# Weight blocks ahead of the token tiles, and a new order of DVE's work, in the prologue of a fused attention and feed-forward kernel

## The chip, the cores and the metric

The kernel runs on the 8 cores of one Trainium2 chip, each core on one of the 8 elements of the batch, with no traffic between the cores. The metric is the device time in microseconds (us) of the slowest core. Shown times are of one core (core 2 is the slowest of the profiled execution) unless a row says otherwise.

## The reference

Input x is 8 x 2048 x 1024 in float32. The layer norms x, adds an attention and a feed-forward branch, and the residual:

```python
xn = _layernorm(x, axis=-1)
x = x + attn(xn, Wq, bq, Wk, bk, Wv, bv) + ffn(xn, ...)
# attn: q = xn @ Wq + bq; k = xn @ Wk + bk; v = xn @ Wv + bv
#       scores = q @ k.T / 32, causal; one softmax over the whole score matrix; w @ v
# ffn:  h = layernorm(xn) * ln_gamma + ln_beta; w1, w2 dequantised from int32 codes in groups of 128
#       y = silu(h @ w1 + fc1_bias); z = y @ w2 + fc2_bias; residual xn + 0.5 * z
```

## The kernel before, in words

Five instruction streams are written out in order, one for each engine: TensorE (PE), ScalarE (ACT), VectorE (DVE), GpSimd (POOL) and SyncE (SP, which issues all DMAs into one queue). They wait for each other by semaphores. Each engine works its stream strictly in order, so an instruction that waits holds all that stand behind it. Behind the prologue, the streams follow a table of due times; the change touches only the prologue, which is written out by hand at the end of each `prog_` function.

The scores are computed as xn N xn.T, with N = Wk Wq.T (transposed layouts), so the prologue first multiplies the two weight matrices. Each comes in eight blocks of 128 rows (`ec`, block 0 to 7, 512 KB each for q and k; block 0 in halves). bf16 matmuls are done in pairs of a high and a low half: ACT's `w_hi(ec)` writes the bf16 high halves of both blocks (WQT[0], WKT[0]), DVE's `w_lo(ec)` the rests (WQT[1], WKT[1]), and TensorE does 21 matmuls for each block (7 tiles t of N, three products of halves), one block after the other, into seven PSUM banks. Tiles 7 to 15 of N follow with all eight blocks each. ACT's `n_hi(t)` and DVE's `n_lo(t)` split the finished tiles of N into halves.

Meanwhile the statistics of the layer norm are made for the last 512 tokens (chunk c = 3), which are the first to be worked on: four tiles of 128 tokens (`xnat(u)` loads them, u = 0 to 3) go through DVE's `bn(u)`. `stats(0, s)`, s = 0 to 14, is a chain of small steps on DVE, which needs ACT's `sqrt(0)` ahead of step 2 and `sqrt(1)` ahead of step 10. `dg(3)` then writes three products (ROWS: mean and two scales, spread on a diagonal), and TensorE's `row(3, r)` turns each into a row broadcast to all partitions, which ACT's `rowev(3, r)` copies back. In TensorE's stream these rows stand at fixed places:

```python
for ec in range(ND - 1):
    ...
row(3, 0, PB[7]).then_inc(p_row, 1)      # waits for the first product of dg(3)
for t in range(7):
    ...                                  # block 7 for tile t; row(3, 1) behind t = 2, row(3, 2) behind t = 5
```

With the rows there, DVE makes the normed tokens, transposed, in eight steps p = 0 to 7: `xu(p)` (subtract; needs the third row), `xn(p)` (scale), from which ACT and POOL make high and low halves and the second norm (`xh`, `hs`, `xl`, `hh`, `hl`). `w_bias(b, ec)` sums weight block ec times a bias on DVE (b = 1: k weights, whose result ACT copies to CB as soon as TensorE has summed it; b = 0: q weights, for the columns K). `col(p)` sums xn times CB. The feed-forward and attention slots begin when N, the normed tokens and K are there; for units u = 4 to 7 ACT does the statistics with `stat(u)` in place of `bn(u)`: a sum of a token tile, then a sum of squares about the mean.

Of the kernel before, what the change touches and what calls it, by code (L numbers as in the profile page):

```python
# [16 lines left out]
ND = 8  # L17
# [428 lines left out]
def build_nc():  # L446
# [159 lines left out]
    d_xnat, d_w, d_wh = ring("d_xnat", 4), ring("d_w", 8), sem("d_wh")  # L606
# [18 lines left out]
    a_as = sem("a_as")  # L625
# [62 lines left out]
    def n_bn(u):  # L688

        return 2 * u + 2 if u < 4 else 2 * u - 6  # L690

# [282 lines left out]
    def prog_act(scalar):  # L974
# [18 lines left out]
        def stat(u):  # L993

            t, n = XTILE[u], 5 * (u - 4)
            w.wait_ge(d_xnat[u % 4], 32)
            scalar.activation(XNAT[u][:], XNAT[u][:], AF.Copy, accum_out=AST[:, 0:1]).then_inc(a_as, 1)
# [9 lines left out]
        def n_hi(t):  # L1007
            kt, hf = divmod(t, 2)
            w.wait_ge(p_n, t + 1)
            w.wait_ge(v_bn, 8)  # L1010
            scalar.activation(NW[:, 0, kt, hf * CW:hf * CW + CW], PB[MBANK[t]][:], AF.Copy).then_inc(a_n, 1)
# [64 lines left out]
        def f1(n):  # L1076
            kind, ci, k, g = tile_of(n)
            K = ci * NF + k
            w.wait_ge(a_as, 20)
            w.wait_ge(a_sf, K - 1)  # L1080
            w.wait_ge(p_f, n + 1)
            scalar.activation(YP[K % 2][:], PB[ffn_bank(n)][:], AF.Identity, scale=S1[:, k * 8:k * 8 + 1],  # L1082
                              bias=B1[:, k:k + 1]).then_inc(a_f1, 1)
# [110 lines left out]
        for hf in range(2):  # L1194
            w_hi0(hf)
        for ec in range(1, 6):
            w_hi(ec)
        sqrt(0)
        w_hi(6)
        sqrt(1)  # L1200
        w_hi(7)
        rowev(3, 0)
# [74 lines left out]
    def prog_dve(vector):  # L1277
# [34 lines left out]
        def stats(i, s):  # L1312
# [6 lines left out]
            if s == 0:  # L1319
                if i == 1:  # L1320
                    w.wait_ge(a_as, 20)
                else:
                    w.wait_ge(v_bn, (n_bn(3), 0, n_bn(15))[i])
                ins = vector.tensor_scalar(ve, var, EPS, None, ALU.add)
            elif s == 1:
# [546 lines left out]
    def prog_sp(sync):  # L1872
        w = Waits(sync)

        def xnat(u):
            t = XTILE[u]
            if 4 <= u < 8:
                w.wait_ge(v_bn, n_bn(u - 4))
            if u in (6, 7):
                w.wait_ge(a_as, 5 * (u - 5))  # L1880
            elif u >= 12:
                w.wait_ge(v_bn, n_bn(u - 4))
            elif u >= 8:
                w.wait_ge(p_n, 16)
# [231 lines left out]
        for p in range(ND):
# [145 lines left out]
```

## Time and profile before

| | |
|---|---|
| median of 3 runs | 1699.88 us (1698.06 to 1703.39) |
| the profiled execution | 1695.9 us |
| its span on the slowest core (core 2) | 1694.1 us |
| spans of the 8 cores | 1688.3 to 1694.1 us |
| TensorE busy | 1650.2 us, 97% of the span |
| DVE, ACT, POOL busy | 1349.2, 943.4 and 1101.4 us |

The span runs from the first to the last instruction of the core. Matmuls are pipelined, so a busy TensorE is not one at its peak. The rows read from the trace stand further down.

### The profile page before, as it was taken

To read this page: it belongs to the slowest core of one execution; us is meant where nothing else is said; L and a number is where in the kernel's file an instruction comes from. 1 tells how busy PE (TensorE), PEld (TensorE's weight loads), DVE (VectorE), ACT (ScalarE), POOL (GpSimd) and SP (SyncE) were. 2 spreads that over 40 slices of the span, in tenths; PEclk is the share of its full clock that TensorE was granted. 3 is DMA by queue.
4 is the path that set the end of the run, shared out by engine and by line. 5 is a ranking of instruction groups with operands and counts; after the bars stand their busy time and mean duration, and the time that the engine had idled before them with its cause. 6 is when DMAs were issued, how large, how long until landed. Compare 5 with 4: busy or idle time off the path is not lost.

```text
span 1694.1 us, 32145 instructions; the slowest of 8 cores (1688.3 to 1694.1 us)
## 1 busy us (share of the span) xinstructions
PE 1650.2 (97%) x7775; PEld 772.3 (46%) x7932; DVE 1349.2 (80%) x1900; ACT 943.4 (56%) x1478; POOL 1101.4 (65%) x903
## 2 busy tenths in 40 slices
PE   7999999999999999999999999999999999999998
PEld 3444444454444444445444444444445444444443
DVE  6889997887878898888886777877786877777675
ACT  3466676666664555545563578888544333333333
POOL 0446786676766797676675578877775555555555
PEclk9989999999999999999999999999999999999999
DMA  9247755556558353435447566556516634432212
GB/s 287 90 150 215 220 172 182 170 198 213 199 170 249 126 170 119 131 119 167 156 162 228 184 190 210 188 177 195 163 51 192 192 97 143 134 100 75 88 63 100
DMA packets 139282, 272.56 MB, mean 161 GB/s; under 512 B 16224, under 2 KB 23392, under 8 KB 139104
## 3 DMA queue, kind: packets, MB, share of 16 engines
q1 hardware_dynamic: 139104, 270.50, 50.3%
q8 instruction: 74, 1.21, 0.3%
q14 instruction: 104, 0.85, 0.2%
HBM read 186.55 MB, written 83.89 MB: 160 GB/s over the span
## 4 chain that ended last, share of the span: by engine, by line
PE 87%; DVE 6%; issue 3%; DMA 2%; SPq 1%; ACT 0%; DVEq 0%; POOL 0%; ACTq 0%; POOLq 0%
PE PB L827 12%; PE PB L835 12%; PE PB L837 12%; PE PB L826 12%; PE PB L958 10%; PE PB L910 10%; PE PB L897 9%; PE PB L940 8%; DVE YP L1469 2%; DMA WS<-wqk 1%; DVE ACC L1486 1%; DMA Q<-hq 1%; DVE ACQ L1400 1%; DVE XN L1428 1%; PE PB L767 1%
## 5 line engine op out<-in xcount | busy, mean ns | idle before, releaser
L1769 POOL TENSOR_TENSOR ACC<-ACC,TMP 128x512 f32<-128x512 f32 x510 | 658.1, 1292 | 418.9 <-ACT TMP L1099 385.2
L1469 DVE SCALAR_TENSOR_TENSOR YP<-PB,CST,YP 128x512 f32<-128x512 f32 x896 | 669.3, 747 | 166.7 <-PE PB L827 122.4
L1099 ACT ACTIVATE TMP<-PB,CST 128x512 f32<-128x512 f32 x494 | 338.2, 685 | 571.7 <-PE PB L837 565.8
L1486 DVE SCALAR_TENSOR_TENSOR ACC<-PB,CST,ACC 128x512 f32<-128x512 f32 x514 | 383.4, 747 | 142.1 <-PE PB L837 123.5
L835 PE MATMUL PB<-Y,Q 128*128 128x512 bf16 x1003 | 380.1, 379 | 8.5 <-DVE YP L1469 6.7
L827 PE MATMUL PB<-H,Q 128*128 128x512 bf16 x1006 | 382.1, 380 | 2.2 <-DVE ACC L1486 0.4
L837 PE MATMUL PB<-Y,Q 128*128 128x512 bf16 x1006 | 381.2, 379 | 2.4 <-DVE YP L1469 1.2
L826 PE MATMUL PB<-H,Q 128*128 128x512 bf16 x992 | 376.7, 380 | 3.4 <-DMA Q<-hq 1.3
L958 PE MATMUL PB<-PP,VT 128*128 128x512 bf16 (+3 forms) x947 | 262.1, 347 | 0.7
L910 PE MATMUL PB<-XC,BT 128*128 128x512 bf16 (+3 forms) x947 | 259.7, 347 | 0.8
L897 PE MATMUL PB<-XC,NW 128*128 128x512 bf16 x746 | 238.9, 381 | 0.5
L1755 POOL TENSOR_TENSOR Y<-YF,Y 128x512 bf16<-128x512 f32 x128 | 151.5, 1183 | 52.6 <-ACT YF L1108 52.4
L835 PEld LDWEIGHTS PB<-Y,Q 128*128 128x128 bf16 x1024 | 100.3, 98 | 126.3 <-issue 17.3
L826 PEld LDWEIGHTS PB<-H,Q 128*128 128x128 bf16 x1024 | 100.6, 98 | 118.5 <-issue 8.8
L827 PEld LDWEIGHTS PB<-H,Q 128*128 128x128 bf16 x1024 | 100.3, 98 | 112.1 <-issue 2.5
L837 PEld LDWEIGHTS PB<-Y,Q 128*128 128x128 bf16 x1024 | 100.2, 98 | 111.0 <-issue 1.4
L958 PEld LDWEIGHTS PB<-PP,VT 128*128 128x128 bf16 x960 | 92.7, 98 | 104.6
L910 PEld LDWEIGHTS PB<-XC,BT 128*128 128x128 bf16 x960 | 91.6, 98 | 102.2
L940 PE MATMUL PB<-VR,VR 128*128 128x512 bf16 x378 | 125.0, 379 | 0.5
L1082 ACT ACTIVATE YP<-PB,CST 128x512 f32<-128x512 f32 x128 | 99.3, 776 | 33.6 <-PE PB L827 32.9
L897 PEld LDWEIGHTS PB<-XC,NW 128*128 128x128 bf16 x768 | 75.7, 99 | 91.2 <-issue 2.1
L751 PE MATMUL PB<-WQT,WKT 128*128 128x512 bf16 x377 | 85.2, 384 | 15.2 <-ACT WQT L991 8.6
(131 smaller groups left out, 1501.9 us busy)
## 6 DMA issues: line engine op xcount, KB each, us to landing
Q<-hq SPq DMA_DIRECT2D x192, 256.0 KB, 3.3
QST<-q SPq DMA_DIRECT2D x64, 512.0 KB, 5.7
hq<-Q SPq DMA_DIRECT2D x64, 256.0 KB, 2.9
VR<-hW SPq DMA_DIRECT2D x14, 1024.0 KB, 7.9
XNAT<-x SPq DMA_DIRECT2D x16, 512.0 KB, 7.7
hD<-DO SPq DMA_DIRECT2D x32, 256.0 KB, 3.0
VR<-hD SPq DMA_DIRECT2D x8, 1024.0 KB, 8.8
WS<-wqk SPq DMA_DIRECT2D x14, 512.0 KB, 18.7
```

The source lines that it names most:

```text
L826: tensor.matmul(ps[:], wt, H[:, g, 0, :], start=True, stop=False)
L827: tensor.matmul(ps[:], wt, H[:, g, 1, :], start=False, stop=True).then_inc(p_f, 1)
L835: tensor.matmul(ps[:], wt, Y[k % 2][:, 0, :], start=True, stop=False)
L837: tensor.matmul(ps[:], wt, Y[k % 2][:, 1, :], start=False, stop=True).then_inc(p_f, 1)
L897: i = tensor.matmul(ps[:], NW[:, h, kt, b * 128:b * 128 + 128], XC[a][:, l, kt, :], start=(kt == 0 and (h, l) == (0, 0)), stop=(kt == ND - ...
L910: i = tensor.matmul(ps[:, 0:CW - lo], BT[:, h, i8, jj * 128:jj * 128 + 128], XC[b][:, l, i8, lo:CW], start=(i8 == 0 and (h, l) == (0, 0)), ...
L940: i = tensor.matmul(ps[:], left, VR[lw % 4][:, kt, l, :], start=(kt == 0 and (h, l) == (0, 0)), stop=(kt == 3 and (h, l) == (1, 0)))
L958: i = tensor.matmul(ps[:, lo:CW], VT[j][:, h, b * 128:b * 128 + 128], PP[m % 32][:, l, 0:CW - lo], start=(j == 0 and (h, l) == (0, 0)), st ...
L1099: scalar.activation(TMP[u % 4][:], PB[ffn_bank(n)][:], AF.Identity, scale=sc).then_inc(a_f2, 1)
L1469: vector.scalar_tensor_tensor(YP[K % 2][:], PB[ffn_bank(n)][:], S1[:, k * 8 + g:k * 8 + g + 1], YP[K % 2][:], ALU.mult, ALU.add).then_inc( ...
L1486: vector.scalar_tensor_tensor(ACC[:, g, :], PB[ffn_bank(n)][:], sc, ACC[:, g, :], ALU.mult, ALU.add).then_inc(v_f2, 1)
L1769: gpsimd.tensor_tensor(ACC[:, g, :], ACC[:, g, :], TMP[u % 4][:], ALU.add).then_inc(g_acc, 1)
```

## The change

The order of the loads on SP changes: weight blocks 3 and 4 are issued ahead of the token tiles, and the tiles go between the blocks behind them. Tiles 0 and 1 of the tokens get their statistics from ACT (`stat(0)`, `stat(1)`) and no longer from DVE. On DVE the bias sums of the k weights stand between the low halves, `stats(0, ...)` from step 2 on and `dg(3)` stand behind the low halves of block 7, `xn(1)` stands ahead of `n_lo(1)`, `col(0)` and `col(1)` ahead of `n_lo(5)` and `n_lo(6)`, and `n_lo(12)` ahead of `col(7)`. On ACT both square roots stand behind the high halves of block 7. The counts that the waits use (`n_bn`, `n_as`) follow. TensorE's and POOL's streams stay as they were.

```diff
--- before.py
+++ after.py
@@ -687,7 +687,11 @@
 
     def n_bn(u):
 
-        return 2 * u + 2 if u < 4 else 2 * u - 6
+        return 2 * u - 2 if u < 4 else 2 * u - 10
+
+    def n_as(u):
+
+        return 5 * (0, 1, 0, 0, 2, 3, 4, 5)[u] + 5
 
 
     MBANK = [0, 1, 2, 3, 4, 5, 6, 0, 1, 2, 3, 4, 5, 6, 7, 4]
@@ -992,8 +996,8 @@
 
         def stat(u):
 
-            t, n = XTILE[u], 5 * (u - 4)
-            w.wait_ge(d_xnat[u % 4], 32)
+            t, n = XTILE[u], n_as(u) - 5
+            w.wait_ge(d_xnat[u % 4], 16 * (u // 4 + 1))
             scalar.activation(XNAT[u][:], XNAT[u][:], AF.Copy, accum_out=AST[:, 0:1]).then_inc(a_as, 1)
             w.wait_ge(a_as, n + 1)
             scalar.activation(MV[:, t, 0:1], AST[:, 0:1], AF.Copy, scale=1.0 / D).then_inc(a_as, 1)
@@ -1007,7 +1011,7 @@
         def n_hi(t):
             kt, hf = divmod(t, 2)
             w.wait_ge(p_n, t + 1)
-            w.wait_ge(v_bn, 8)
+            w.wait_ge(v_bn, n_bn(3))
             scalar.activation(NW[:, 0, kt, hf * CW:hf * CW + CW], PB[MBANK[t]][:], AF.Copy).then_inc(a_n, 1)
 
         def rowev(c, r):
@@ -1076,7 +1080,7 @@
         def f1(n):
             kind, ci, k, g = tile_of(n)
             K = ci * NF + k
-            w.wait_ge(a_as, 20)
+            w.wait_ge(a_as, n_as(7))
             w.wait_ge(a_sf, K - 1)
             w.wait_ge(p_f, n + 1)
             scalar.activation(YP[K % 2][:], PB[ffn_bank(n)][:], AF.Identity, scale=S1[:, k * 8:k * 8 + 1],
@@ -1193,12 +1197,15 @@
         scalar.activation(NEGM[:], ONES[:, 0:1], AF.Copy).then_inc(a_neg, 1)
         for hf in range(2):
             w_hi0(hf)
-        for ec in range(1, 6):
+        for ec in range(1, 5):
             w_hi(ec)
+        stat(0)
+        w_hi(5)
+        stat(1)
+        w_hi(6)
+        w_hi(7)
         sqrt(0)
-        w_hi(6)
         sqrt(1)
-        w_hi(7)
         rowev(3, 0)
         n_hi(0)
         rowev(3, 1)
@@ -1318,9 +1325,11 @@
             w.wait_ge(v_st, 15 * i + s)
             if s == 0:
                 if i == 1:
-                    w.wait_ge(a_as, 20)
+                    w.wait_ge(a_as, n_as(7))
                 else:
                     w.wait_ge(v_bn, (n_bn(3), 0, n_bn(15))[i])
+                if i == 0:
+                    w.wait_ge(a_as, n_as(1))
                 ins = vector.tensor_scalar(ve, var, EPS, None, ALU.add)
             elif s == 1:
                 ins = vector.tensor_copy(MR[:, 0, cols], mean)
@@ -1629,50 +1638,54 @@
         k_lo0(1)
         w_lo(1)
         w_lo(2)
-        bn(0)
-        bn(1)
         setup()
-        for ec in range(2):
-            w_bias(1, ec)
+        w_bias(1, 0)
         w_lo(3)
+        w_bias(1, 1)
+        w_lo(4)
         w_bias(1, 2)
+        w_bias(1, 3)
+        w_lo(5)
+        w_bias(1, 4)
         bn(2)
-        w_lo(4)
+        w_lo(6)
         bn(3)
         for s in range(2):
             stats(0, s)
-        w_lo(5)
+        w_lo(7)
         for s in range(2, 10):
             stats(0, s)
-        w_lo(6)
+        w_bias(1, 5)
         for s in range(10, 15):
             stats(0, s)
         dg(3)
-        w_lo(7)
-        w_bias(1, 3)
+        w_bias(1, 6)
         n_lo(0)
-        for ec in range(4, ND):
-            w_bias(1, ec)
+        w_bias(1, 7)
         xu(0)
         xn(0)
         xu(1)
-        n_lo(1)
         xn(1)
-        n_lo(2)
-        n_lo(3)
+        for t in range(1, 4):
+            n_lo(t)
         w_bias(0, 0)
+        w_bias(0, 1)
         n_lo(4)
+        col(0)
+        col(1)
         n_lo(5)
         n_lo(6)
-        w_bias(0, 1)
-        col(0)
-        col(1)
-        for p in range(2, ND):
+        for p in range(2, ND - 1):
             xu(p)
             xn(p)
             col(p)
             n_lo(5 + p)
             w_bias(0, ACORDER[0][p])
+        xu(7)
+        xn(7)
+        n_lo(12)
+        col(7)
+        w_bias(0, ACORDER[0][7])
         stats(1, 0)
         n_lo(13)
         n_lo(14)
@@ -1874,10 +1887,11 @@
 
         def xnat(u):
             t = XTILE[u]
-            if 4 <= u < 8:
+            if u in (4, 5):
+                w.wait_ge(a_as, n_as(u - 4))
+            elif u in (6, 7):
                 w.wait_ge(v_bn, n_bn(u - 4))
-            if u in (6, 7):
-                w.wait_ge(a_as, 5 * (u - 5))
+                w.wait_ge(a_as, n_as(u - 2))
             elif u >= 12:
                 w.wait_ge(v_bn, n_bn(u - 4))
             elif u >= 8:
@@ -2102,17 +2116,18 @@
             sync.dma_start(out=out_h[dt, :, c * CW:c * CW + CW], in_=HFR[(u - ND) % 5][:]
                            ).then_inc(d_out[(u - ND) % 5], 16)
 
-        w_load(0)
-        w_load(1)
-        w_load(2)
-        xnat(0)
-        xnat(1)
+        for ec in range(3):
+            w_load(ec)
         sync.dma_start(out=CST[:], in_=cst_h).then_inc(d_cst, 16)
         w_load(3)
+        w_load(4)
+        xnat(0)
+        w_load(5)
+        xnat(1)
         xnat(2)
+        w_load(6)
         xnat(3)
-        for ec in range(4, ND):
-            w_load(ec)
+        w_load(7)
         for p in range(ND):
             xtld(p)
         xnat(4)
```

On SP, the stretch behind weight block 2 (names end in a buffer's number: WS0n is q block n, WS1n is k block n, XNATn is token tile n). Before:

```order
L1885 DMA XNAT0_179<-x 128x1024
L1885 DMA XNAT1_180<-x 128x1024
L2110 DMA CST_259<-cst 128x840
L1894 DMA WS03_116<-wqk 128x1024
L1894 DMA WS13_124<-wqk 128x1024
L1885 DMA XNAT2_181<-x 128x1024
L1885 DMA XNAT3_182<-x 128x1024
L1894 DMA WS04_117<-wqk 128x1024
L1894 DMA WS14_125<-wqk 128x1024
```

And in the changed kernel:

```order
L2121 DMA CST_259<-cst 128x840
L1908 DMA WS03_116<-wqk 128x1024
L1908 DMA WS13_124<-wqk 128x1024
L1908 DMA WS04_117<-wqk 128x1024
L1908 DMA WS14_125<-wqk 128x1024
L1899 DMA XNAT0_179<-x 128x1024
L1908 DMA WS05_118<-wqk 128x1024
L1908 DMA WS15_126<-wqk 128x1024
L1899 DMA XNAT1_180<-x 128x1024
```

Blocks 3 and 4 have moved ahead of the token tiles, and CST ahead of block 3.

On ACT, from the high halves of block 6 (WS06, WS16) to the first copied row; SQ is the square root of the statistics. Before:

```order
L984 ACTIVATE WQT0_109<-WS06_119 128x1024
L985 ACTIVATE WKT0_111<-WS16_127 128x1024
L980 ACTIVATE SQ_266<-VE_265 128x4
L984 ACTIVATE WQT0_109<-WS07_120 128x1024
L985 ACTIVATE WKT0_111<-WS17_128 128x1024
L1021 ACTIVATE ROWS3_225<-PB7 128x512
```

And in the changed kernel:

```order
L988 ACTIVATE WQT0_109<-WS06_119 128x1024
L989 ACTIVATE WKT0_111<-WS16_127 128x1024
L988 ACTIVATE WQT0_109<-WS07_120 128x1024
L989 ACTIVATE WKT0_111<-WS17_128 128x1024
L984 ACTIVATE SQ_266<-VE_265 128x4 x2
L1025 ACTIVATE ROWS3_225<-PB7 128x512
```

Both square roots now stand behind block 7. Between blocks 4 and 5, and 5 and 6, the changed stream has five rows each for the token sums.

On DVE, the stretch that ends with the three ROWS products of dg(3) (L1356 before, L1365 in the changed kernel). WS07 and WS17 are the low halves of block 7, SCALAR_TENSOR_TENSOR into ACQ1 is a bias sum, RECIPROCAL is step 2 and step 10 of the statistics. Before:

```order
L1362 TENSOR_TENSOR WQT1_110<-WS06_119,WQT0_109 128x1024
L1365 TENSOR_TENSOR WKT1_112<-WS16_127,WKT0_111 128x1024
L1340 RECIPROCAL MR_268<-SQ_266 128x4
L1305 TENSOR_TENSOR NA_267<-MR_268 128x4
L1307 TENSOR_TENSOR NA_267<-NA_267,VE_265 128x4
L1309 TENSOR_SCALAR NA_267<-NA_267 128x4
L1310 TENSOR_TENSOR MR_268<-MR_268,NA_267 128x4
L1356 TENSOR_TENSOR ROWS3_225<-CST_259,MR_268 128x512 x3
L1362 TENSOR_TENSOR WQT1_110<-WS07_120,WQT0_109 128x1024
L1365 TENSOR_TENSOR WKT1_112<-WS17_128,WKT0_111 128x1024
L1400 SCALAR_TENSOR_TENSOR ACQ1_289<-WS13_124,CST_259,ACQ1_289 128x1024
```

And in the changed kernel:

```order
L1371 TENSOR_TENSOR WQT1_110<-WS07_120,WQT0_109 128x1024
L1374 TENSOR_TENSOR WKT1_112<-WS17_128,WKT0_111 128x1024
L1338 RECIPROCAL MR_268<-SQ_266 128x4
...
L1346 TENSOR_SCALAR VE_265<-NA_267 128x4
L1409 SCALAR_TENSOR_TENSOR ACQ1_289<-WS15_126,CST_259,ACQ1_289 128x1024
L1349 RECIPROCAL MR_268<-SQ_266 128x4
L1312 TENSOR_TENSOR NA_267<-MR_268 128x4
L1314 TENSOR_TENSOR NA_267<-NA_267,VE_265 128x4
L1316 TENSOR_SCALAR NA_267<-NA_267 128x4
L1317 TENSOR_TENSOR MR_268<-MR_268,NA_267 128x4
L1365 TENSOR_TENSOR ROWS3_225<-CST_259,MR_268 128x512 x3
L1409 SCALAR_TENSOR_TENSOR ACQ1_289<-WS16_127,CST_259,ACQ1_289 128x1024
```

The low halves of block 7 stood behind the ROWS products, and now stand ahead of steps 2 to 14 and of the products, with the bias sum of block 5 between.

## Rows read from the trace of the kernel before

**Rows 1.** The page's part 1: busy time, share of the span, instructions.

```profile
PE 1650.2 (97%) x7775; PEld 772.3 (46%) x7932; DVE 1349.2 (80%) x1900; ACT 943.4 (56%) x1478; POOL 1101.4 (65%) x903
```

**Rows 2.** Timeline of TensorE: start, length, line, tiles, count, idle before.

```profile
8.60 15.28 PE L751 MATMUL PB<-WQT,WKT 128*128 128x512 bf16 x62 [8.60 <-ACT WQT L991]
...
26.23 4.69 PE L751 MATMUL PB<-WQT,WKT 128*128 128x512 bf16 x21 [2.35 <-ACT WKT L985]
...
32.54 13.76 PE L751 MATMUL PB<-WQT,WKT 128*128 128x512 bf16 x62 [1.62 <-ACT WKT L985]
...
46.13 1.02 PE L767 MATMUL PB<-ROWS,ONES 128*128 128x512 f32 x2
...
48.12 1.67 PE L751 MATMUL PB<-WQT,WKT 128*128 128x512 bf16 x7 [0.54 <-DVE WKT L1365]
...
52.43 1.02 PE L767 MATMUL PB<-ROWS,ONES 128*128 128x512 f32 x2
...
98.95 5.34 PE L751 MATMUL PB<-WQT,WKT 128*128 128x512 bf16 x24 [1.71 <-DVE NW L1405]
...
106.87 2.30 PE L760 MATMUL PB<-ONES,ACQ 128*128 128x1 f32 x12 [1.07 <-DVE ACQ L1400]
...
112.64 0.63 PE L826 MATMUL PB<-H,Q 128*128 128x512 bf16 x1
```

**Rows 3.** Timeline of ACT in the prologue.

```profile
14.88 1.06 ACT L984 ACTIVATE WQT<-WS 128x1024 bf16<-128x1024 f32 x1 [1.12 <-DMA WS<-wqk]
...
24.08 1.06 ACT L984 ACTIVATE WQT<-WS 128x1024 bf16<-128x1024 f32 x1 [7.20 <-DMA WS<-wqk]
...
53.55 0.60 ACT L1021 ACTIVATE ROWS<-PB 128x512 f32<-128x512 f32 x1 [1.72 <-PE PB L767]
...
65.42 0.16 ACT L1025 ACTIVATE CB<-PB 128x8 f32<-128x8 f32 x1
...
79.92 1.04 ACT L997 ACTIVATE XNAT<-XNAT 128x1024 f32<-128x1024 f32 x1
...
82.87 0.20 ACT L1005 ACTIVATE MV<-AST 128x1 f32<-128x1 f32 x1
```

**Rows 4.** Issue of block 7's last load (SP's timeline); time to landing.

```profile
20.03 1.26 SPq L1894 DMA_DIRECT2D WS<-wqk  x1
...
WS<-wqk SPq DMA_DIRECT2D x1, 512.0 KB, 19.9
```

**Rows 5.** Timeline of DVE in the prologue.

```profile
22.70 1.28 DVE L1400 SCALAR_TENSOR_TENSOR ACQ<-WS,CST,ACQ 128x1024 f32<-128x1024 f32 x1
...
38.19 0.17 DVE L1329 RECIPROCAL MR<-SQ 128x4 f32<-128x4 f32 x1
...
40.18 1.23 DVE L1362 TENSOR_TENSOR WQT<-WS,WQT 128x1024 bf16<-128x1024 f32 x1
...
42.46 0.17 DVE L1340 RECIPROCAL MR<-SQ 128x4 f32<-128x4 f32 x1
...
43.81 1.90 DVE L1356 TENSOR_TENSOR ROWS<-CST,MR 128x512 f32<-128x512 f32 x3
...
55.31 0.69 DVE L1428 TENSOR_TENSOR XN<-ACC,ROWS 128x512 f32<-128x512 f32 x1
...
61.59 1.29 DVE L1405 TENSOR_TENSOR NW<-PB,NW 128x512 bf16<-128x512 f32 x2 [0.65 <-ACT NW L1011]
...
67.42 0.54 DVE L1448 TENSOR_SCALAR COL<-XN,CB,PR 128x512 f32<-128x512 f32 x1
...
68.74 0.68 DVE L1428 TENSOR_TENSOR XN<-ACC,ROWS 128x512 f32<-128x512 f32 x1
```

**Rows 6.** Windows: length, busy us (count) PE, PEld, DVE, ACT, POOL; PEclk.

```profile
80.00:98.00 18.00, 17.14 (x78) 7.64 (x78) 17.17 (x14) 14.99 (x33) 12.99 (x9) 1.00 0.50 160
106.00:108.00 2.00, 1.13 (x8) 1.17 (x8) 2.00 (x3) 0.85 (x4) 1.37 (x1) 0.82 0.03 2
116.00:118.00 2.00, 2.00 (x7) 0.80 (x6) 1.00 (x4) 0.00 (x0) 0.00 (x0) 0.62 1.04 406
```

## The prediction

> **What bounds the kernel now.** I read the page first. TensorE is busy for 97% of the span [rows 1], and from the feed-forward slots on its stream is dense, so what the prologue does to the moment at which those slots start is passed on to the end one for one. The change ends there too: no row of the order behind the prologue differs. So I read the first 130 us of the timelines, TensorE first. In TensorE's rows the reader is to look for the idle times and their releasers. There are two early ones, 2.35 us ahead of weight block 3 and 1.62 us ahead of block 4, both ended by ACT's high half of the block [rows 2]; ACT in turn had waited for the DMA, 7.20 us ahead of block 3 [rows 3]. Then come 0.54 us for DVE's low half of block 7, 1.71 us ahead of the last tile of N (a DVE low half of N), and 1.07 us ahead of the bias columns K (DVE's last bias sum) [rows 2]. The first two are paid back later: what ends the last two is DVE, which at 80 to 98 us is busy for 17.17 of 18.00 us [rows 6]. So the prologue's end is set by when DVE begins its run of equal steps xu, xn, col, n_lo, w_bias for p = 2 to 7, that is by xu(2), which starts at 68.74 us [rows 5]. I follow each edit to that instruction and take its shift as the shift of the end.
>
> **The change: the loads.** All blocks go through one queue, and they land in the order in which they are issued. Block 2 had landed by 14.88 us [rows 3]; the last half of block 7, issued at 20.03 us, took 19.9 us to land, so it landed at 39.9 us [rows 4]. In these 25.1 us there were ten 512 KB weight transfers, four of x and the 420 KB of CST: 14.8 units at 1.69 us. In the new order I estimate from this: CST 16.2, block 3 19.6, block 4 23.0, x0 24.6, block 5 28.0, x1 29.7, x2 31.4, block 6 34.8, x3 36.5, and block 7 at 39.9 as before, since the same bytes stand ahead of it. ACT needs 1.06 us for each half of a block [rows 3], so blocks 3 and 4 are ready by 21.7 and 25.1 us. TensorE ends block 2 at 26.23 - 2.35 = 23.9 us and spends some 4.5 us on each block (21 matmuls, 4.69 us with the last one's drain [rows 2]), so it wants them at 23.9 and 28.4 us: both waits go, 2.35 + 1.62 = 3.97 us. Blocks 5 and 6 are wanted at 33.0 and 37.5 us and are ready at about 30.3 and 37.0 us. TensorE then ends block 6 at 46.0 - 4.0 = 42.0 us.
>
> **The change: the token sums on ACT.** One takes from 79.92 to 83.07 us, 3.15 us [rows 3]. The first would run at 25.1 to 28.3, the second at 30.3 to 33.5 us: they lie in ACT's waits for blocks 5 and 6 and delay the high half of block 5 by 0.3 us, which TensorE's 2.7 us of slack hides; without that slack they would cost 0.3 us. DVE is rid of two sums, and five of its bias sums (1.28 us each [rows 5]) fill its waits between the low halves. By my count DVE has then caught up with the loads by 40 us and waits for block 7. So these edits cost nothing, and what they free is idle time.
>
> **The change: the order behind block 7.** This is the term that counts. TensorE's stream has row(3,0) ahead of block 7's matmuls, and row(3,0) waits for the first of DVE's three ROWS products. Before, these stood ahead of block 7's low halves, began at 43.81 us and were ready when TensorE came at 46.13 us [rows 2, 5]. Now DVE has to do the low halves of block 7 first, then the steps 2 to 9 of the statistics, a bias sum, steps 10 to 14, and then the products. From the landing at 39.9: ACT's high half from 40.0 to 41.1, DVE starts at 41.2; the pair of low halves takes 42.46 - 40.18 = 2.28, to 43.5; steps 2 to 9 take 40.18 - 38.19 = 1.99, to 45.5; the bias sum 1.28, to 46.75; steps 10 to 14 take 43.81 - 42.46 = 1.35, to 48.1; the first product a third of 1.90, to 48.75 [rows 5]. The square roots on ACT lie right behind its high half of block 7 and hide behind DVE's low halves and bias sum. So row(3,0) starts at 48.8 us, 2.7 us later than before, after 6.8 us in which TensorE has nothing to do.
>
> From there to xu(0): in before row(3,0) to row(3,2) is 52.43 - 46.13 = 6.30 us, of which 0.7 went with the wait for block 7's low half (0.54 and what of TensorE's pipeline lies ahead of it), which is gone: 5.6 us. ACT's copy of row(3,2) ends at 54.15, 1.7 us after the row starts, and xu(0) follows [rows 2, 3]. So xu(0) at full clock comes at 48.8 + 5.6 + 1.8 = 56.2 us, against 55.31 [rows 5], where the four bias sums, now done, held it.
>
> From xu(0) to xu(2): xn(0) releases POOL and ACT, whose chain of six halves of N, xh and hh ends with CB at 65.58 us [rows 3], 10.27 us after xu(0); nothing in that chain is moved. In the new order col(0) and col(1) stand ahead of n_lo(5) and n_lo(6), so DVE waits for CB there and then has col(0), col(1) (68.74 - 67.42 = 1.32) and two low halves (1.29 [rows 5]) before xu(2). xu(2) comes at 56.2 + 10.3 + 0.1 + 1.3 + 1.3 = 69.2 us, 0.4 us later than 68.74. The other reordering, n_lo(12) ahead of col(7), swaps two neighbours in the last step and can give back 0.2 us, a wait of DVE on itself; I count 0 to 0.2 us.
>
> **The clock.** Of a wait as long as 6.8 us the trace has no second case inside a dense stream. After the gap of 2.35 us, 21 matmuls took 4.69 us, so the clock had stayed high [rows 2]; in the sparse stretch from 104.3 us on, the granted clock fell inside 106 to 108 us (mean 0.82, so at about 107.3), after 3.0 us [rows 6]. 6.8 us is longer than the second, so I take it that the clock falls to 1.2 GHz. How much a cold array costs is bounded by two rows. At the start of the kernel the first 62 matmuls took 15.28 us; at the pace of the 21 in 4.69 us they would have taken 13.4 to 13.8 (with and without the drain of the last), so a start from rest lost 1.5 to 1.9 us. After the dense restart at 112.64 us matmuls take 0.63 us until the clock is back inside 116 to 118 us (mean 0.62, so at about 117.5), 4.9 us, of which half is lost, 2.4 us [rows 2, 6]. All of it would lie between row(3,0) and row(3,2). I take 2.0, between the two. The Trainium skill, TensorE: Matmul & The Clock Gate, "HAM oscillation — how this bites in real kernels", speaks against the change here: waits between batches of matmuls that are long enough to throttle the array make each next batch start cold, at a price of half the throttled time. By the rows on waits alone the sum would be +0.4 us, by that rule +2.4 us; two short waits that kept the clock are made into one that should not.
>
> **Sum.** +0.4 + 2.0 - 0.1 = +2.3 us. The profiled execution took 1695.9 us with a span of 1694.1; it would take 1698.2. It lies 4.0 us under the median of the three runs, 1699.9, so against that median I forecast 1702.2 us.
>
> **The rivals.** First, *the clock holds or comes back at once*: +0.3 to +0.4 us, 1700.3 us. For it: the early waits left the clock alone; against it: the fall at 107.3 us.
>
> Second, *faster*: TensorE doesn't wait at row(3,0), and the 3.97 us come through. Then row(3,0) starts at 42.1, xu(0) at 49.5, 6.7 us earlier than in the sum's full-clock case, and xu(2) at 62.5: 6.2 us gained, 1693.7 us. It needs block 7 to land at 33.2 us, 18.3 us for what took 25.1, or the products ahead of block 7's low halves, where they no longer stand. It gains anything at all from a start of row(3,0) before 48.4 us at full clock, and before 46.4 us if the clock falls. For it: the early waits and some 9 us of DVE's work do leave the path. Against it: the bytes ahead of block 7 are the same, and 8.9 us of ACT's and DVE's work lies between its landing and the row.
>
> Third, *clearly slower*: the clock stays low over the whole way from row(3,0) to row(3,2), which then takes 11.2 us instead of 5.6: +6.0 us, 1705.9 us. For it: the low stretch of before, from 107.3 to 117.5 us, was 10.2 us in all; against it: its dense part was 4.9.
>
> That the loads do not arrive in the new order is a rival in name only: it would leave the 3.97 us in place, but block 7's landing and with it row(3,0) would be as in the sum.
>
> **How the numbers follow.** The forecast has 0.62, the holding clock 0.19, faster 0.06, clearly slower 0.13. About 0.3% (5.1 us) is what a measurement of this kernel can tell from no change. The forecast and the holding clock are under it, and I leave a little of them to the scatter of the runs (1698.06 to 1703.39): faster 0.06, same 0.79, slower 0.15. The range begins between the faster case and the lowest run with +0.4, at 1696.5, and ends at the slower case and a little over, 1706.5 us.
>
> **What would show it.** In the profile of the changed kernel: no idle time of TensorE ahead of blocks 3 to 6; one of 6 to 7.5 us ahead of row(3,0), ended by DVE's ROWS products; a granted clock of 0.5 somewhere in 44 to 54 us; xu(0) at 57 to 59.5 us and xu(2) 1.5 to 3.5 us later than 68.74; the waits ahead of the last tile of N and of K still ended by DVE. The prediction is wrong if row(3,0) starts before 47 us, if block 7 lands much earlier or later than 39.9, if the clock stays high through the gap, or if DVE's steps for p = 2 to 7 change their length.

## The result: 0.2% slower

The changed kernel takes 1701.6 us (median of 20 runs, 1699.5 the fastest), the kernel before 1698.7 us (20 runs). The ratio is 1.002, 95% interval 1.0011 to 1.003, so some 3 us slower: inside the range, on the side of the forecast's +2.3, and under the 0.3% that was to separate a difference from none. Runs in which the clock of a whole die was held down (up to 2006 and 2028 us) are left out of every ratio here; without them the two medians are 1700.3 and 1697.2 us.

The profiled execution took 1702.55 us. From the page of the profile after, the span and the first line of part 1, which answers to [rows 1]:

```profile
span 1701.0 us, 32315 instructions; the slowest of 8 cores (1693.8 to 1701.0 us)
...
PE 1663.6 (98%) x7932; PEld 774.2 (46%) x7932; DVE 1345.6 (79%) x1894; ACT 948.7 (56%) x1492; POOL 1103.2 (65%) x903
```

TensorE seems to be busy 13 us longer with the same work, but most of that is missing records: the page before is of core 2, which has 7775 of the 7932 matmuls. On core 3, which has all of them in both profiles, TensorE is busy for 1658.3 us before and 1663.6 us after, 5.3 us more. TensorE's timeline on the slowest core (core 3), which answers to [rows 2]: start, length, line, tiles, count, idle before.

```profile
8.96 28.87 PE L755 MATMUL PB<-WQT,WKT 128*128 128x512 bf16 x126 [8.96 <-ACT WQT L995]
38.86 4.69 PE L755 MATMUL PB<-WQT,WKT 128*128 128x512 bf16 x21 [1.03 <-ACT WKT L989]
50.02 2.05 PE L771 MATMUL PB<-ROWS,ONES 128*128 128x512 f32 x2 [6.47 <-DVE ROWS L1365]
...
57.19 1.02 PE L771 MATMUL PB<-ROWS,ONES 128*128 128x512 f32 x2
...
102.20 5.34 PE L755 MATMUL PB<-WQT,WKT 128*128 128x512 bf16 x24 [0.21 <-DVE NW L1414]
...
110.33 2.03 PE L764 MATMUL PB<-ONES,ACQ 128*128 128x1 f32 x12 [1.31 <-DVE ACQ L1409]
```

Six blocks, 126 matmuls, run without a gap: the waits of 2.35 and 1.62 us are gone (on the eight cores of before the two came to 3.2 to 4.1 us together). In their place stands one of 6.47 us ahead of row(3,0), which starts at 50.02 and no longer at 46.13, and whose two matmuls take 2.05 us where they took 1.02. The windows of the same core say why (length, busy us and count of PE, PEld, DVE, ACT, POOL; then the granted clock, third from the right, as in [rows 6]):

```profile
44.00:46.00 2.00, 0.00 (x0) 0.00 (x0) 1.48 (x7) 0.00 (x0) 0.00 (x0) 1.00 1.14 309
46.00:48.00 2.00, 0.00 (x0) 0.00 (x0) 1.79 (x5) 0.20 (x1) 0.00 (x0) 0.55 0.80 273
48.00:50.00 2.00, 0.00 (x0) 0.01 (x1) 1.48 (x7) 0.00 (x0) 0.00 (x0) 0.50 0.40 158
50.00:52.00 2.00, 1.98 (x3) 0.78 (x4) 2.00 (x3) 0.00 (x0) 0.00 (x0) 0.50 0.10 41
52.00:54.00 2.00, 2.00 (x9) 0.75 (x8) 0.27 (x1) 1.19 (x2) 0.00 (x0) 0.74 0.00 0
54.00:56.00 2.00, 2.00 (x9) 0.92 (x8) 1.88 (x2) 0.50 (x3) 0.00 (x0) 1.00 0.00 0
```

In the wait the granted clock falls to 0.5, which is 1.2 GHz, and it is back at 1.00 only inside 52 to 54 us, after the row and the first three of the nine matmuls behind it. On the other cores it is back between 53 and 57 us. In the kernel before it was 1.00 on all cores from 40 to 60 us. The rule of the Trainium skill that the prediction weighed (TensorE: Matmul & The Clock Gate, "HAM oscillation — how this bites in real kernels"), that a long wait makes the next batch start cold, is borne out by these rows.

DVE's timeline of the same core shows what the row waits for. It answers to [rows 5].

```profile
37.87 1.23 DVE L1371 TENSOR_TENSOR WQT<-WS,WQT 128x1024 bf16<-128x1024 f32 x1 [1.66 <-ACT WQT L988]
...
42.29 1.23 DVE L1371 TENSOR_TENSOR WQT<-WS,WQT 128x1024 bf16<-128x1024 f32 x1
...
44.57 0.17 DVE L1338 RECIPROCAL MR<-SQ 128x4 f32<-128x4 f32 x1
...
46.63 1.28 DVE L1409 SCALAR_TENSOR_TENSOR ACQ<-WS,CST,ACQ 128x1024 f32<-128x1024 f32 x1
47.83 0.17 DVE L1349 RECIPROCAL MR<-SQ 128x4 f32<-128x4 f32 x1
...
49.18 1.90 DVE L1365 TENSOR_TENSOR ROWS<-CST,MR 128x512 f32<-128x512 f32 x3
...
59.00 0.69 DVE L1437 TENSOR_TENSOR XN<-ACC,ROWS 128x512 f32<-128x512 f32 x1 [3.02 <-ACT ROWS L1025]
...
72.33 0.68 DVE L1437 TENSOR_TENSOR XN<-ACC,ROWS 128x512 f32<-128x512 f32 x1
...
107.22 0.69 DVE L1414 TENSOR_TENSOR NW<-PB,NW 128x512 bf16<-128x512 f32 x1 [1.31 <-ACT NW L1015]
```

From the start of block 7's low halves (42.29) the row has the two low halves, steps 2 to 9, a bias sum, steps 10 to 14 and the first product ahead of it, without a pause but for the 0.1 us steps of the chain. ACT's rows show when the blocks come:

```profile
21.24 1.06 ACT L988 ACTIVATE WQT<-WS 128x1024 bf16<-128x1024 f32 x1 [3.25 <-DMA WS<-wqk]
...
36.71 1.06 ACT L988 ACTIVATE WQT<-WS 128x1024 bf16<-128x1024 f32 x1 [1.66 <-DMA WS<-wqk]
...
41.11 1.06 ACT L988 ACTIVATE WQT<-WS 128x1024 bf16<-128x1024 f32 x1 [2.39 <-DMA WS<-wqk]
```

One core can mislead, so here are the same points as medians over the eight cores of each profile, in us, taken from the timelines; the experiments e1 to e7 follow below. "wait" is TensorE's idle time just ahead of row(3,0).

| kernel | row(3,0) | wait | row(3,2) | xu(0) | xu(2) | ratio to before, 95% |
|---|---|---|---|---|---|---|
| before | 46.35 | 0 | 52.65 | 55.5 | 69.0 | |
| after | 50.2 | 6.7 | 58.1 | 60.0 | 73.3 | 1.0020 (1.0011 to 1.0030) |
| e1 | 46.5 | 3.6 | 56.0 | 57.8 | 71.1 | 1.0007 (0.9998 to 1.0017) |
| e2 | 49.9 | 0.9 | 55.6 | 57.4 | 70.7 | 1.0011 (1.0002 to 1.0019) |
| e3 | 53.8 | 6.5 | 61.7 | 63.5 | 76.9 | 1.0050 (1.0037 to 1.0063) |
| e4 | 50.8 | 7.5 | 58.2 | 60.0 | 73.6 | 1.0045 (1.0031 to 1.0060) |
| e5 | 43.4 | 0 | 50.6 | 52.4 | 65.7 | 0.9973 (0.9963 to 0.9983) |
| e6 | 44.0 | 0 | 51.5 | 53.3 | 66.5 | 0.9973 (0.9960 to 0.9985) |
| e7 | 53.6 | 7.1 | 61.1 | 63.0 | 76.6 | 1.0065 (1.0051 to 1.0079) |

So xu(2) comes 4.3 us later than before, on the median core, and the time grew by about 3 us. The way from row(3,0) to row(3,2) is better taken core by core than from two medians: 6.3 us on every core of before, 7.2 to 8.7 us after, with a median of 8.3.

### The profile page after: what moved, and what is told of

It reads as the page before. It is cut to its first block, busy times and chain, and to the rows that moved or that the text cites. A ratio compares the mean times of both kernels' runs of the same rounds, so it can differ in the third digit from the quotient of the medians.

```text
span 1701.0 us, 32315 instructions; the slowest of 8 cores (1693.8 to 1701.0 us)
## 1 busy us (share of the span) xinstructions
PE 1663.6 (98%) x7932; PEld 774.2 (46%) x7932; DVE 1345.6 (79%) x1894; ACT 948.7 (56%) x1492; POOL 1103.2 (65%) x903
## 3 DMA queue, kind: packets, MB, share of 16 engines
q1 hardware_dynamic: 139104, 270.50, 50.2%
## 4 chain that ended last, share of the span: by engine, by line
PE 89%; DVE 4%; DMA 3%; issue 2%; SPq 1%; ACT 1%; POOL 0%; DVEq 0%; ACTq 0%; POOLq 0%
PE PB L839 13%; PE PB L841 13%; PE PB L830 12%; PE PB L831 12%; PE PB L962 10%; PE PB L901 9%; PE PB L914 9%; PE PB L944 8%; DMA WS<-wqk 1%; PE PB L771 1%; DVE XN L1437 1%; DVE YP L1478 1%; DMA hX<-XN 1%; DVE ACQ L1409 1%; SPq L1908 0%
## 5 line engine op out<-in xcount | busy, mean ns | idle before, releaser
L839 PE MATMUL PB<-Y,Q 128*128 128x512 bf16 x1024 | 388.3, 379 | 6.7 <-DVE YP L1478 6.5
L830 PE MATMUL PB<-H,Q 128*128 128x512 bf16 x1024 | 389.5, 380 | 5.0 <-ACT TMP L1103 2.1
L831 PE MATMUL PB<-H,Q 128*128 128x512 bf16 x1024 | 389.6, 380 | 0.0
L841 PE MATMUL PB<-Y,Q 128*128 128x512 bf16 x1024 | 388.5, 379 | 0.0
L962 PE MATMUL PB<-PP,VT 128*128 128x512 bf16 (+2 forms) x960 | 265.4, 347 | 0.0
L914 PE MATMUL PB<-XC,BT 128*128 128x512 bf16 (+3 forms) x960 | 264.0, 348 | 0.0
L901 PE MATMUL PB<-XC,NW 128*128 128x512 bf16 x768 | 246.2, 383 | 0.0
L1768 POOL TENSOR_TENSOR Y<-YF,Y 128x512 bf16<-128x512 f32 x128 | 151.5, 1184 | 52.5 <-ACT YF L1112 52.4
```

The lines of the kernel that those rows point to most:

```text
L830: tensor.matmul(ps[:], wt, H[:, g, 0, :], start=True, stop=False)
L831: tensor.matmul(ps[:], wt, H[:, g, 1, :], start=False, stop=True).then_inc(p_f, 1)
L839: tensor.matmul(ps[:], wt, Y[k % 2][:, 0, :], start=True, stop=False)
L841: tensor.matmul(ps[:], wt, Y[k % 2][:, 1, :], start=False, stop=True).then_inc(p_f, 1)
L901: i = tensor.matmul(ps[:], NW[:, h, kt, b * 128:b * 128 + 128], XC[a][:, l, kt, :], start=(kt == 0 and (h, l) == (0, 0)), stop=(kt == ND - ...
L914: i = tensor.matmul(ps[:, 0:CW - lo], BT[:, h, i8, jj * 128:jj * 128 + 128], XC[b][:, l, i8, lo:CW], start=(i8 == 0 and (h, l) == (0, 0)), ...
```

## The experiments

The theory was the prediction's: the statistics and products behind block 7's low halves make row(3,0) late, and the wait costs a stretch of low clock on top; early loads, token sums and bias sums only trade idle time. The rivals: the early loads do reach the end; the token sums on ACT delay something; the reordering behind xu(0) costs more than counted.

### e1: the products ahead of block 7's low halves again

```diff
-        w_hi(7)
         sqrt(0)
+        w_hi(7)
         sqrt(1)
...
-        w_lo(7)
-        for s in range(2, 10):
-            stats(0, s)
-        w_bias(1, 5)
-        for s in range(10, 15):
+        for s in range(2, 15):
             stats(0, s)
         dg(3)
+        w_lo(7)
+        w_bias(1, 5)
         w_bias(1, 6)
```

> DVE's statistics steps 2 to 14 and its ROWS products stand ahead of block 7's low halves again, with the square root sqrt(0) ahead of ACT's high halves of block 7; loads and token sums as in the changed kernel. Theory (the order behind block 7 is the cost): DVE has its statistics ready to go on at 42.3 us, 3.4 us of steps follow without the bias sum, so row(3,0) starts at 46.5 to 47 us instead of 50.0, after a wait of about 3.3 us instead of 6.5. Block 7's low halves then end at about 50.3 us and hold the first tile, so row(3,2) starts near 54.6 instead of 57.2 and xu(0) comes 2 to 3 us earlier: 1698.5 to 1699.7 us, level with the kernel before. Rival (the load order or the token sums on ACT are the cost): no change against the changed kernel, 1701.6 us.

Measured: ratio 1.0007 (0.9998 to 1.0017), not to be told from before. Row(3,0) comes 3.7 us earlier than in the changed kernel, at 46.5, where it was before. What was not foreseen is the clock. TensorE's timeline of e1 on its slowest core (core 6):

```profile
46.32 1.77 PE L771 MATMUL PB<-ROWS,ONES 128*128 128x512 f32 x2 [3.63 <-DVE ROWS L1365]
47.88 1.36 PE L755 MATMUL PB<-WQT,WKT 128*128 128x512 bf16 x2
49.79 3.15 PE L755 MATMUL PB<-WQT,WKT 128*128 128x512 bf16 x7 [0.55 <-DVE WKT L1374]
...
55.89 1.02 PE L771 MATMUL PB<-ROWS,ONES 128*128 128x512 f32 x2
```

A wait of 3.63 us was enough: seven matmuls took 3.15 us where they took 1.67 before [rows 2]. The windows of this core show the granted clock (third from the right, as above):

```profile
44.00:46.00 2.00, 0.00 (x0) 0.00 (x0) 1.35 (x6) 0.02 (x1) 0.00 (x0) 1.00 1.00 312
46.00:48.00 2.00, 1.68 (x3) 0.45 (x3) 2.00 (x4) 0.00 (x0) 0.00 (x0) 0.65 0.85 293
...
50.00:52.00 2.00, 2.00 (x6) 0.71 (x5) 1.90 (x2) 0.60 (x1) 0.00 (x0) 0.50 0.05 20
```

So row(3,0) to row(3,2) took 9.6 us on this core (7.8 to 10.4 on the eight, 10.0 in the median) and not 6.3, and of the 3.7 us only 2.2 reached row(3,2) and xu(2). The order behind block 7, with the wait it makes, is the change's main cost, and the shorter wait gave none of the clock back.

### e2: the wait filled with matmuls

```diff
+        for _ in range(28):
+            tensor.matmul(PB[7][:], WKT[0][:, 5, 0:128], WQT[0][:, 5, 0:CW], start=True, stop=True)
         row(3, 0, PB[7]).then_inc(p_row, 1)
```

> 28 matmuls whose result nobody reads stand on TensorE ahead of row(3,0), in the bank that row(3,0) then overwrites; at 0.216 us each they fill 6.0 of the 6.5 us of the wait. Theory: row(3,0) starts where it did (49 to 50.5 us), the granted clock stays 1.00 through 40 to 60 us, the way from row(3,0) to row(3,2) shrinks from 7.2 to 5.6 us, and the run gains 1.5 to 2.4 us: 1699.2 to 1700.1 us. Rival (the cold clock is hidden behind DVE's or ACT's work, and the late row alone is the cost): 1701.6 us.

The 28 matmuls write a bank that row(3,0) overwrites. Measured: ratio 1.0011 (1.0002 to 1.0019). Row(3,0) stands where it stood (49.9). TensorE's timeline on the slowest core (core 2; the row at 43.38 is the filling):

```profile
43.38 6.21 PE L778 MATMUL PB<-WQT,WKT 128*128 128x512 bf16 x27
51.19 1.10 PE L771 MATMUL PB<-ROWS,ONES 128*128 128x512 f32 x2 [1.60 <-DVE ROWS L1367]
...
56.87 1.02 PE L771 MATMUL PB<-ROWS,ONES 128*128 128x512 f32 x2
```

The granted clock is 1.00 from 40 to 60 us on every core, and row(3,0) to row(3,2) takes 5.7 us (56.87 - 51.19) on every core, against 7.2 to 8.7 in the changed kernel. That isolates the clock: it costs 1.5 to 3.1 us between the rows, 2.7 in the median. Xu(2) comes 2.6 us earlier; in the time it is 0.0009 of 1697, some 1.5 us, with intervals that overlap.

### e3: the old loads under the new order

```diff
-        sync.dma_start(out=CST[:], in_=cst_h).then_inc(d_cst, 16)
-        w_load(3)
-        w_load(4)
         xnat(0)
-        w_load(5)
         xnat(1)
+        sync.dma_start(out=CST[:], in_=cst_h).then_inc(d_cst, 16)
+        w_load(3)
         xnat(2)
-        w_load(6)
         xnat(3)
-        w_load(7)
+        for ec in range(4, ND):
+            w_load(ec)
```

> Only the order of the loads is that of the kernel before (token tiles 0 and 1 ahead of block 3, 2 and 3 ahead of block 4); the streams of the engines are those of the changed kernel. Theory: block 7 lands when it did, since the same bytes are ahead of it, so row(3,0) starts within 0.7 us of 50.0; TensorE's waits ahead of blocks 3 and 4 are back (3 to 4 us together) and the wait at row(3,0) shrinks by as much, to 2.5 to 3.5 us. The time is that of the changed kernel, 1701.6 us, or up to 2 us less where the shorter wait keeps the clock high. Rival (what the earlier blocks save reaches the end): 3 to 4 us more, 1704.6 to 1705.6 us.

Measured: ratio 1.005 (1.0037 to 1.0063). My expectation missed, and the rival's came nearer. TensorE's waits ahead of blocks 3 and 4 are back, but they are not how the loads reach the end: the wait ahead of row(3,0) is as long as in the changed kernel (6.5), with row(3,0) 3.6 us later. DVE's timeline (core 6) shows the way:

```profile
24.92 1.23 DVE L1371 TENSOR_TENSOR WQT<-WS,WQT 128x1024 bf16<-128x1024 f32 x1 [3.90 <-ACT WQT L988]
...
31.24 1.23 DVE L1371 TENSOR_TENSOR WQT<-WS,WQT 128x1024 bf16<-128x1024 f32 x1 [2.75 <-ACT WQT L988]
...
45.56 1.23 DVE L1371 TENSOR_TENSOR WQT<-WS,WQT 128x1024 bf16<-128x1024 f32 x1
...
52.46 1.90 DVE L1365 TENSOR_TENSOR ROWS<-CST,MR 128x512 f32<-128x512 f32 x3
```

DVE idles 3.90 and 2.75 us for blocks 3 and 4, then has more to do than the time to block 7 holds: from 31.24 on its rows follow each other without a wait of over 0.2 us, and it reaches block 7 at 45.56 instead of 42.29 (46.1 instead of 42.5 in the median over the cores). In the changed kernel DVE reached block 7 with only 0 to 1.3 us to spare (it waited 0.28 to 1.28 us on six cores and not at all on cores 1 and 3). So the new loads carry 3.6 us, through DVE. The time is 0.0030, some 5 us, above that of the changed kernel; what is behind the 3.6 us was not followed.

### e7: the new order alone

To see whether e3's loss was DVE's or that of ACT's token sums, e7 takes before's loads and before's `bn(0)`, `bn(1)` on DVE, and only the engines' orders are new. Against the kernel before:

```diff
-        for ec in range(2):
-            w_bias(1, ec)
+        w_bias(1, 0)
         w_lo(3)
+        w_bias(1, 1)
+        w_lo(4)
...
-        w_lo(5)
+        w_lo(7)
         for s in range(2, 10):
             stats(0, s)
-        w_lo(6)
+        w_bias(1, 5)
         for s in range(10, 15):
             stats(0, s)
         dg(3)
-        w_lo(7)
```

> The kernel before with the order of the engines' work alone: the bias sums between the low halves, the statistics and ROWS products behind block 7, XN ahead, both square roots behind block 7; loads in the old order, and DVE does all four token sums where it did. It asks why e3 was 3.3 us later at row(3,0) than the changed kernel. If DVE's backlog is the cause (its work cannot start before the late blocks 3 and 4), row(3,0) starts at 52.5 to 54 us here too, and the ratio is 1.004 to 1.006. If ACT's token sums ahead of blocks 5 and 6 were the cause, row(3,0) starts at 49.5 to 51 us and the ratio is 1.001 to 1.003.

Measured: ratio 1.0065 (1.0051 to 1.0079), a little above what was expected; row(3,0) at 53.6, as in e3 (53.8). DVE's timeline of e7 (core 3; its w_lo is L1367, its ROWS L1361):

```profile
25.41 1.23 DVE L1367 TENSOR_TENSOR WQT<-WS,WQT 128x1024 bf16<-128x1024 f32 x1 [1.98 <-ACT WQT L988]
...
45.83 1.23 DVE L1367 TENSOR_TENSOR WQT<-WS,WQT 128x1024 bf16<-128x1024 f32 x1
...
52.71 1.90 DVE L1361 TENSOR_TENSOR ROWS<-CST,MR 128x512 f32<-128x512 f32 x3
```

Without any token sum on ACT the same picture: the backlog is DVE's.

### e4: the token sums back on DVE

```diff
-        stat(0)
         w_hi(5)
-        stat(1)
...
+        bn(0)
         w_lo(5)
+        bn(1)
         w_bias(1, 4)
```

> The statistics of token tiles 0 and 1 are DVE's again (one ahead of block 5's low halves, one behind them) and ACT has none; all else as in the changed kernel. Theory: DVE idles for some 3.7 us between 20 and 38 us, which takes most of the two sums of 1.5 us each, so row(3,0) starts 0 to 1 us later: 1701.6 to 1702.6 us. Rival (the sums on ACT are a gain that the late row hides in part): 2 to 3 us more, 1703.6 to 1704.6 us.

Measured: row(3,0) 0.6 us later, as expected, and xu(2) 0.3 us later; but the ratio is 1.0045 (1.0031 to 1.006), some 4 us above that of the changed kernel, which was not expected. The prologue to xu(2) does not hold these 4 us. By xu(7) it is 0.7 us. The granted clock holds more of them: its mean from 100 to 130 us is 0.83 on all eight cores, where six of eight had 0.89 in the changed kernel and five of eight in before (0.06 of 30 us is 1.8 us), and the two slowest cores (6 and 7, 1706.1 and 1704.6 us) have a second low stretch at the first change of chunk in the feed-forward. From the windows of e4's core 6:

```profile
430.00:433.00 3.00, 3.00 (x13) 2.15 (x12) 3.00 (x6) 0.70 (x2) 3.00 (x3) 0.53 0.97 318
433.00:436.00 3.00, 3.00 (x9) 1.14 (x9) 1.14 (x2) 1.38 (x4) 1.52 (x2) 0.50 0.82 197
```

Why it has these stretches more often than the changed kernel wasn't settled.

### e5: the statistics ahead of the low halves of blocks 6 and 7

If the row is late because its work stands behind block 7, and DVE idles for blocks 5 and 6, the third and fourth token tile can come ahead of block 6 and the statistics with them:

```diff
-        w_hi(6)
-        w_hi(7)
         sqrt(0)
+        w_hi(6)
         sqrt(1)
+        w_hi(7)
...
-        w_bias(1, 4)
         bn(2)
-        w_lo(6)
         bn(3)
-        for s in range(2):
+        for s in range(10):
             stats(0, s)
-        w_lo(7)
...
+        w_lo(6)
         for s in range(10, 15):
             stats(0, s)
         dg(3)
-        w_bias(1, 6)
+        w_lo(7)
+        for ec in range(4, 7):
+            w_bias(1, ec)
...
-        w_load(6)
         xnat(3)
+        w_load(6)
         w_load(7)
```

> The changed kernel with three moves: token tile 3 is loaded ahead of block 6; DVE does both token sums behind block 5's low halves, the statistics' steps 0 to 9 ahead of block 6's low halves, and steps 10 to 14 and the ROWS products ahead of block 7's; ACT's square roots stand ahead of its high halves of blocks 6 and 7; the bias sum of block 4 goes behind block 7. Theory (the place of the products and the arrival of the last token tile set row(3,0), and with a short wait the clock stays high): block 6 lands one transfer later, so TensorE waits about 1.7 us ahead of it; the products are ready at 42 to 43 us, when TensorE comes at 44, so it does not wait at row(3,0), and about 1 us for block 7's low halves behind it; row(3,2) starts at 50 to 51.5 us against a median over the cores of 58.1 in the changed kernel and 52.7 before, xu(0) at 52 to 53.5. Time: 2 to 4 us under the kernel before, ratio 0.9975 to 0.999. Rival (DVE's run of steps is held by ACT and POOL from elsewhere, or the token sums on ACT cost): no better than e1, ratio 1.0007.

Measured: ratio 0.9973 (0.9963 to 0.9983) to before on the same chip, some 4.6 us faster than before and a little more than was expected, and so the version that beats both. TensorE's timeline on its slowest core (core 5):

```profile
39.36 4.69 PE L755 MATMUL PB<-WQT,WKT 128*128 128x512 bf16 x21 [1.11 <-ACT WKT L989]
43.89 1.02 PE L771 MATMUL PB<-ROWS,ONES 128*128 128x512 f32 x2
...
46.14 0.38 PE L755 MATMUL PB<-WQT,WKT 128*128 128x512 bf16 x1 [1.01 <-DVE WQT L1371]
47.28 1.67 PE L755 MATMUL PB<-WQT,WKT 128*128 128x512 bf16 x7 [0.76 <-DVE WKT L1374]
...
51.59 1.02 PE L771 MATMUL PB<-ROWS,ONES 128*128 128x512 f32 x2
```

No wait at row(3,0), two short ones for block 7's low halves, and the seven matmuls take the 1.67 us of full clock. Xu(2) comes 3.2 us earlier than before. That is near what the early waits were (3.2 to 4.1 us), once the row does not give them back; the other moves of e5 are in this number too.

### e6: e5 with the old order behind xu(0)

```diff
-        w_bias(0, 1)
         n_lo(4)
-        col(0)
-        col(1)
         n_lo(5)
         n_lo(6)
-        for p in range(2, ND - 1):
+        w_bias(0, 1)
+        col(0)
+        col(1)
+        for p in range(2, ND):
...
-        n_lo(12)
-        col(7)
```

> As e5, with DVE's order from n_lo(4) on as in the kernel before: n_lo(4) to n_lo(6) and the bias sum of block 1 ahead of col(0) and col(1), and col(7) ahead of n_lo(12). Theory: DVE's wait of 0.65 us for CB ahead of col(0) is filled and the wait of 1.31 us ahead of n_lo(12) for ACT's high half is gone, while the collisions with POOL that those places avoid come back; from xu(0) to xu(2) and through the last step 0.5 to 1.5 us less than in e5. Rival (the new order of the tail is the better one): equal to or up to 0.5 us above e5.

Measured: ratio 0.9973 (0.996 to 0.9985), the same as e5; of the gain of 0.5 to 1.5 us that was expected, 0.15 us stand from xu(0) to xu(2) and 0.2 us in the last step, and none of it in the time. On a core (core 2) of each, DVE waits in other places (first e6, then e5):

```profile
63.81 0.69 DVE L1414 TENSOR_TENSOR NW<-PB,NW 128x512 bf16<-128x512 f32 x1 [2.12 <-ACT NW L1015]
```

```profile
62.89 1.17 DVE L1457 TENSOR_SCALAR COL<-XN,CB,PR 128x512 f32<-128x512 f32 x1 [0.65 <-ACT CB L1029]
```

With the old order it waits 2.12 us for ACT's n_hi(6), with the new one 0.65 us for CB; from xu(0) to xu(2) that is 13.2 against 13.3 us. ACT's chain sets this stretch either way. In the last step xu(7) to the next statistics takes 6.42 us in the old order and 6.64 in the new.

## Why the prediction held in sign and place, and where it missed

**The early waits: right for TensorE, but for block 6.** Blocks 3 to 5 run without a gap. Ahead of block 6 there is a wait of 1.03 us on core 3 (0 to 1.6 on the eight) which wasn't foreseen: the loads came later than I had estimated. ACT starts block 3 at 21.24 (estimated 19.6 landed), block 6 at 36.71 (34.8) and block 7 at 41.11 (39.9). Part of that lies ahead of the estimate: block 2, from which I counted, was itself 1.1 us later on this core (ACT starts it at 15.98, not 14.88). The wait ahead of block 6 is lost in the longer one behind it.

**"These edits cost nothing, and what they free is idle time": wrong as a reason.** On the changed kernel's own path it comes out, since DVE waits for block 7 on six of eight cores. But its slack there is at most 1.3 us. E3 and e7 show that under the new DVE order the early loads are worth 3.6 us at row(3,0): without them DVE's own backlog, not block 7, would set the row. I had followed the early blocks to TensorE alone, and not to DVE's low halves, which wait for the same blocks. The token sums on ACT are no mere trade of idle time either: with them back on DVE (e4) xu(7) comes 0.7 us later.

**The order behind block 7: right in mechanism, mis-sized.** Forecast was row(3,0) at 48.8, +2.7; it came at 50.02 on core 3 and at 50.2 in the median, +3.9. From ACT's start on block 7 to the row I had 48.8 - 40.0 = 8.8 us, and core 3 took 50.02 - 41.11 = 8.9. The working of DVE was right step by step; what was late was block 7. I took its landing, 39.9, from core 2 of before alone; the median over its eight cores is 40.4. And the premise that it lands as before, since the same bytes stand ahead of it, missed: after, the median is 41.2 (41.5 on core 2, 41.0 on core 3). It is 40.9 to 41.2 in the four profiles with the new loads as they are (after, e1, e2, e4) and 40.0 to 40.4 in the three with the old ones (before, e3, e7); e5 and e6, which load the last token tile one place earlier, have 40.0 and 40.6. Why is open. The wait (6.8 forecast, 6.5 on core 3 and 6.7 in the median) stayed the same because TensorE came later too: on core 3 by 1.5 us, most of it for block 6.

**The clock: fell as forecast; 2.0 forecast, 2.7 measured in the median.** The prediction's row(3,0) to row(3,2) is 5.6 us at full clock, 5.7 in e2; in the changed kernel it is 7.2 us (core 3) to 8.7 us (core 4). The rival of a clock that holds is out, and so is the one in which it stays low over the whole way (11.2 us): it was back at 53 us on core 3 and at 57 us, the latest, on core 4. One bound of its price, the loss of 1.5 to 1.9 us at the start, counts the 62 matmuls on record where the three blocks have 63.

**xu(0) to xu(2): 13.0 forecast, 13.3 measured.** DVE waits 0.65 us for CB; what came out longer is col(0), 1.17 us as in the row of e5, where it took 0.54 before [rows 5]. **The tail: -0.1 forecast.** From xu(2) to xu(7) it takes 31.14 us where it took 31.49 (step 3 is shorter by 0.36), and the last step 6.64 where it took 6.41, so -0.1 in sum, but not for the reason given: the swap itself costs 0.2, as DVE now waits 1.31 us for ACT's half ahead of n_lo(12). What shortened step 3 is the place of the token sums: it is 6.42 us in all six kernels with two of them on ACT, and 6.78 in the three with all of them on DVE (before, e4, e7), where DVE waits 0.46 us ahead of xn(3); e4 differs from the changed kernel in nothing else. How the sums make that wait is open.

**The signs.** Of those named three missed: TensorE idles ahead of block 6, xu(0) comes at 60.0 us in the median (57 to 59.5 were named, and core 3 has 59.0), and xu(2) comes 4.3 us later and not 1.5 to 3.5.

**The sum.** By the medians of the table xu(2) moved by 4.3 us and not by 2.4: 1.2 more at row(3,0), for block 7's landing, 0.3 between the rows and 0.3 on the way to xu(2); 0.1 is left over. That such a shift is passed on to the end holds: the median of the eight spans is 1691.4 us in before's profile and 1696.2 in the one after, 4.8 us more. That the time grew by only 3 us is less than this. One reason may be the runs of before in that comparison: their median is 1697.2 us, and in the two later rounds before took 1696.0 and 1696.1. Another is that the time is that of the slowest of eight cores, and in each kernel some cores have a longer low-clock stretch behind the prologue than others, or one more. In before's profile the five cores with a mean clock of 0.89 from 100 to 130 us took 1688.3 to 1692.4 us; in the one after, the six such cores took 1693.8 to 1698.4, 4.6 us more in the median. The slowest core after has 0.83 there and a stretch near 430 us besides, which no core of before had. Over the nine profiles such a stretch near 430 us stands on six of 72 cores. Which of the two reasons the 1.3 us are is not shown.

So the number 1702.2 came close in part by luck. The shift was forecast too small, and the time it was added to was too high: 1699.9 was the median of three runs, and that of 20 runs of before is 1698.7, from which the same +2.3 gives 1701.0.

## What to carry to other kernels

When a change removes waits on the engine that is the bound, follow the same late data to every other engine that uses it, and look at what that engine must do between its last arrival and the next thing the bound engine needs. A wait of 6.5 us cost 1.5 to 3.1 us of clock on top of itself here, one of 3.6 us no less, and even one of 2 us could bring the clock down; so put the small chain that the bound engine waits for ahead of the last bulk work (e5), or, if it can't be moved, keep the matrix engine busy (e2). Take a landing time from all cores, not from one.

## What was unexpected of the hardware

- A wait of 3.63 us (e1) was followed by 0.5 of the clock, where one of 2.35 us had not been [rows 2]; seven matmuls behind it took 3.15 us instead of 1.67. But the length of a short wait does not decide by itself, as the same block of 21 matmuls shows behind a wait of 2.15 us (e6, core 3, where the clock fell) and behind one of 2.84 us (e3, core 6, where it did not):

```profile
40.23 6.38 PE L755 MATMUL PB<-WQT,WKT 128*128 128x512 bf16 x21 [2.15 <-ACT WKT L989]
```

```profile
25.91 4.69 PE L755 MATMUL PB<-WQT,WKT 128*128 128x512 bf16 x21 [2.84 <-ACT WKT L989]
```

  On the cores with complete records, TensorE's waits of 2.0 to 2.8 us in a dense stream were followed by 0.5 of the clock in 12 of 23 cases over the nine profiles; all those of 3.2 us and more were.
- With eight cores loading at once, the eighth block's start on ACT was spread from 40.5 to 42.0 us over the cores of one execution of the changed kernel.
- A single core can have a stretch of half clock deep in a dense stream. From the windows of the changed kernel's slowest core, core 3, at a change of chunk:

```profile
427.00:430.00 3.00, 1.82 (x6) 0.65 (x7) 3.00 (x6) 1.20 (x2) 1.77 (x2) 0.75 1.05 365
430.00:433.00 3.00, 3.00 (x13) 2.30 (x12) 2.73 (x4) 0.63 (x1) 2.18 (x2) 0.50 0.99 309
433.00:436.00 3.00, 3.00 (x10) 1.06 (x9) 0.00 (x0) 2.53 (x5) 1.27 (x1) 0.61 0.59 229
```

  Just ahead of it, up to 428.18 us, TensorE had waited 2.64 us for DVE's YP. Of the three times 3 us, the shares 0.25, 0.50 and 0.39 were not granted, 3.4 us in all, more than the whole difference between the two kernels.
